# Storing v in chunks of 120 tokens, with fp32 products and the first loads moved ahead

## What was changed

- v is made in 25 chunks of 120 tokens of each half, over the boundaries of sequences, instead of 24 chunks of 125; scratch_v keeps its size, its rows now ordered by half first. Of these stores, one in six is issued by ACT, the others by SP.
- Each product of q and v is one fp32 product; the bf16 parts of x and of the weights, and the work that made them, are gone.
- ACT issues q's stores, each right after its eviction, and then the loads of the first pair, before the block ends. The attention's buffers are allocated before `phase_tokens`, which uses some of them as its own; POOL clears them early in the second block.
- A pair's loads of vf are split by half: 38 loads of a pair instead of 30. `ex` holds each half of 375 queries in 12 blocks of 32 (384), 768 in all as before.

```diff
+VCH = 120
+NVC = TC // VCH
+HBLK = -(-HALF // 32)
+HPAD = 32 * HBLK
+NBLK = 2 * HBLK
+NLOADS = 2 + 4 + 4 * HALF_NH + 4 * HALF_NH
...
-            qs = [sbuf(inner, f"qs{k}", [128, L]) for k in range(4)]
-            vs = [sbuf(inner, f"vs{k}", [CH, 2, 2 * NH * D]) for k in range(3)]
+            qs = [at.qx[1][:, k, :] for k in range(NQS)]
+            vs = [at.flat_ext(0, 0, VCH)[:, k * 2048:(k + 1) * 2048].rearrange("p (h c) -> p h c", h=2) for k in range(NVS)]
...
+            def on_act(c):
+                return c % 6 == 5
+            def chunks(b):
+                return range(b * NVC // B, (b + 1) * NVC // B)
...
+            rows_v = scratch_v.rearrange("(h c p) d -> c p h d", h=2, p=VCH)
...
-                    rows_v = scratch_v.rearrange("(b h k p) c -> b k p h c", b=B, h=2, k=PARTS)
-                    for b in range(B):
-                        for p in range(HP):
-                            n = b * HP + p
-                            sp.wait_ge(q_made, n + 1)
-                            sp.dma_start(scratch_qk[n, :, :], qs[n % NQS][:, :]).then_inc(q_stored[n % NQS], 16)
-                        for k in range(PARTS):
-                            c = b * PARTS + k
+                    for c in range(NVC):
+                        if not on_act(c):
                             sp.wait_ge(v_made, 2 * c + 2)
-                            sp.dma_start(rows_v[b, k], vs[c % NVS][:, :, :]).then_inc(v_stored[c % NVS], 16)
+                            sp.dma_start(rows_v[c], vs[c % NVS]).then_inc(v_stored[c % NVS], 16)
...
                         for p in range(HP):
                             n = b * HP + p
                             if n >= 2:
                                 pe.wait_ge(q_made, n - 1)
-                            for k, (i, j) in enumerate(PRODUCTS):
-                                for h in range(2):
-                                    mm = pe.matmul(pq[n % 2][:, h, 0:HALF], wp[i][64 * h:64 * h + 64, p * 128:(p + 1) * 128],
-                                                   xp[j][64 * h:64 * h + 64, b * HALF:(b + 1) * HALF],
-                                                   start=(k == 0), stop=(k == len(PRODUCTS) - 1))
+                            for h in range(2):
+                                mm = pe.matmul(pq[n % 2][:, h, 0:HALF], w32[64 * h:64 * h + 64, p * 128:(p + 1) * 128],
+                                               xt[64 * h:64 * h + 64, b * HALF:(b + 1) * HALF], start=True, stop=True)
...
-                                for k, (i, j) in enumerate(PRODUCTS):
-                                    for h in range(2):
-                                        mm = pe.matmul(pv[f][0:CH, h, :], xp[j][64 * h:64 * h + 64, c * CH:(c + 1) * CH],
-                                                       wp[i][64 * h:64 * h + 64, (1 + f) * 512:(2 + f) * 512],
-                                                       start=(k == 0), stop=(k == len(PRODUCTS) - 1))
+                                for h in range(2):
+                                    mm = pe.matmul(pv[f][0:VCH, h, :], xt[64 * h:64 * h + 64, c * VCH:(c + 1) * VCH],
+                                                   w32[64 * h:64 * h + 64, (1 + f) * 512:(2 + f) * 512],
+                                                   start=True, stop=True)
...
+                    def store_v(b):
+                        for c in chunks(b):
+                            if on_act(c):
+                                act.wait_ge(v_made, 2 * c + 2)
+                                act.dma_start(rows_v[c], vs[c % NVS]).then_inc(v_stored[c % NVS], 16)
+                    def store(n):
+                        act.wait_ge(q_made, n + 1)
+                        act.dma_start(scratch_qk[n, :, :], qs[n % NQS]).then_inc(q_stored[n % NQS], 16)
...
                     for b in range(1, B):
                         q(b)
+                        store_v(b - 1)
+                    act.wait_ge(prepared, 1)
+                    act.wait_ge(xs_stored, 16)
+                    act.wait_ge(ks_stored, 96)
+                    for k in range(HP):
+                        act.wait_ge(q_stored[k], 16)
+                    for k in range(NVS):
+                        act.wait_ge(v_stored[k], 16 * len(range(k, -(-HALF // VCH), NVS)))
+                    at.load_pair(act, 0, 0, 0, scratch_x, scratch_qk, scratch_ks, scratch_v)
+                    store_v(B - 1)
...
-                vec.memset(ex[0][:, :], 0.0)
...
-                vec.memset(vf[1][:, :, :], 0.0).then_inc(vset, 1)
-                vec.wait_ge(vset, 1)
```

More of the change, by code:

```diff
@@ L26 @@
 NG = NT // GROUP
-NBLK = -(-L // 32)
-LBLK = L - 32 * (NBLK - 1)
+HBLK = -(-HALF // 32)
+HPAD = 32 * HBLK
+NBLK = 2 * HBLK
+LBLK = HALF - 32 * (HBLK - 1)
 RING = 6
@@ L37 @@
 SUB = EC // CH
+NLOADS = 2 + 4 + 4 * HALF_NH + 4 * HALF_NH
+NQS, NVS = HALF_NH, 3
+VCH = 120
+NVC = TC // VCH
 PRODUCTS = ((0, 0), (0, 1), (1, 0), (1, 1), (0, 2), (2, 0))
@@ L55, in made_before, with __init__, flat_ext, load_pair @@
     return sum(on_scalar(j) == scalar for j in range(k))
+class Attention:
+    def __init__(self, ctx, sbuf, semaphore):
+        self.qx = [sbuf(ctx, f"qx{k}", [128, HALF_NH, L]) for k in range(2)]
+        self.xs = [sbuf(ctx, f"xs{k}", [128, 2, HALF]) for k in range(2)]
+        self.ksum = [sbuf(ctx, f"ksum{k}", [128, L], BF16) for k in range(2)]
+        self.vb = [sbuf(ctx, f"vb{k}", [128, NT, D]) for k in range(2)]
+        self.vf = [sbuf(ctx, f"vf{k}", [128, NBLK, D]) for k in range(2)]
+        self.ex = [sbuf(ctx, f"ex{k}", [128, 32 * NBLK]) for k in range(2)]
+        self.ext = [sbuf(ctx, f"ext{k}", [128, NBLK, 2, GROUP, ROWS]) for k in range(2)]
+        self.pair_in = [semaphore(ctx, f"pair_in{k}") for k in range(2)]
+        self.xs_stored = semaphore(ctx, "xs_stored")
+        self.ks_stored = semaphore(ctx, "ks_stored")
+        self.q_stored = [semaphore(ctx, f"q_stored{k}") for k in range(NQS)]
+        self.v_stored = [semaphore(ctx, f"v_stored{k}") for k in range(NVS)]
+    def flat_ext(self, k, lo, hi):
+        return self.ext[k][lo:hi, :, :, :, :].rearrange("p k h t r -> p (k h t r)")
+    def load_pair(self, queue, n, b, g, scratch_x, scratch_qk, scratch_ks, scratch_v):
+        into = self.pair_in[g]
+        queue.dma_start(self.ksum[g][0:3 * HALF_NH, :], scratch_ks[3 * HALF_NH * g:3 * HALF_NH * (g + 1),
+                                                                   bass.ds(b * L, L)]).then_inc(into, 16)
+        queue.dma_start(self.xs[g][:, 0, :], scratch_x[:, bass.ds(b, 1), :].rearrange("p o c -> p (o c)")).then_inc(into, 16)
+        for dup in range(2):
+            for k in range(2):
+                queue.dma_start(self.qx[g][64 * dup:64 * dup + 64, k:HALF_NH:2, :],
+                                scratch_qk[bass.ds(n * 2, 2), 64 * k:64 * k + 64, :]
+                                .rearrange("o p c -> p o c")).then_inc(into, 16)
+        for j in range(HALF_NH):
+            head = HALF_NH * g + j
+            cols = slice(NH * D + head * D, NH * D + head * D + D)
+            for h in range(2):
+                row = b * HALF + h * TC
+                p0 = 32 * j + ROWS * h
+                queue.dma_start(self.vb[g][p0:p0 + ROWS, 0:NT - 1, :],
+                                scratch_v[bass.ds(row, ROWS * (NT - 1)), cols]
+                                .rearrange("(t p) d -> p t d", p=ROWS)).then_inc(into, 16)
+                queue.dma_start(self.vb[g][p0:p0 + LROWS, NT - 1, :],
+                                scratch_v[bass.ds(row + ROWS * (NT - 1), LROWS), cols]).then_inc(into, 16)
+        for j in range(HALF_NH):
+            head = HALF_NH * g + j
+            cols = slice(head * D, head * D + D)
+            for h in range(2):
+                row = b * HALF + h * TC
+                queue.dma_start(self.vf[g][32 * j:32 * j + 32, h * HBLK:(h + 1) * HBLK - 1, :],
+                                scratch_v[bass.ds(row, 32 * (HBLK - 1)), cols]
+                                .rearrange("(t p) d -> p t d", p=32)).then_inc(into, 16)
+                queue.dma_start(self.vf[g][32 * j:32 * j + LBLK, (h + 1) * HBLK - 1, :],
+                                scratch_v[bass.ds(row + 32 * (HBLK - 1), LBLK), cols]).then_inc(into, 16)
@@ L78, in build, with phase_tokens @@
         select = sbuf(whole, "select", [128, 128], BF16)
-        phase_tokens(nc, A, sbuf, psum, semaphore, hx, oacc, window, select, scratch_x, scratch_qk, scratch_ks, scratch_v)
-        phase_attend(nc, sbuf, psum, semaphore, oacc, window, select, scratch_x, scratch_qk, scratch_ks, scratch_v)
+        with ExitStack() as middle:
+            at = Attention(middle, sbuf, semaphore)
+            phase_tokens(nc, A, sbuf, psum, semaphore, at, hx, oacc, window, select, scratch_x, scratch_qk, scratch_ks, scratch_v)
+            phase_attend(nc, sbuf, psum, semaphore, at, oacc, window, select, scratch_x, scratch_qk, scratch_ks, scratch_v)
         phase_feed(nc, A, out, sbuf, psum, semaphore, hx, oacc)
```

(143 more changed lines are left out.)

34 lines of the change are left out of this document (2 added, 32 removed).

## The computation

```python
h = token_mixer(x)                                    # [8, 750, 64]
x = layernorm(h)
v = (x @ wqv_w.T + wqv_b).reshape(b, t, 3 * 8, 64)    # q, vf, vb
q, vf, vb = v[:, :, :8], v[:, :, 8:16], v[:, :, 16:]
k = x[:, :, None, :] * wk[None, None]
a[b, s, t, h] = -sum_w |q[b, s, h, w] - k[b, t, h, w]| / sqrt(64)
a = softmax(concat([a, 0], axis=1), axis=1)[:, :t]    # over s, one zero added
bf = einsum('bsdh,bshw->bdhw', a, vf)
bb = einsum('bdsh,bshw->bdhw', a, vb)
o = (bf + bb).sum(axis=2)                             # over heads
h = h + x + (o * sigmoid(1.702 * o)) @ fanin_w.T + fanin_b
h = h + routed_ffn(layernorm(h))
```

## Where the time went without the edit

| what | before |
| --- | --- |
| median of three runs | 8835.77 us |
| profiled execution: time, span | 8840.05 us, 8838.3 us |
| PE matmul busy | 8627.4 us (98%) |
| ACT busy | 7726.5 us (87%) |
| DVE busy | 7247.7 us (82%) |
| score products on PE (L760) busy | 7871.3 us |
| idle time of PE just before L760, ended by DVE's rows | 18.4 us |
| idle time of ACT before its rows (L812), ended by PE | 617.5 us |

### One profiled run, no edit

One profiled execution on the slowest core, in us unless ns is written; L12 is line 12 of the kernel. 1 busy time (PEld: TensorE's weight loads), 2 busy tenths in 40 slices (PEclk: granted clock), 3 DMA queues, 4 the chain that ended last, 5 costly groups with the idle time before them and its releaser, 6 DMA issues. The chain is left out here.

```text
span 8838.3 us, 249843 instructions
## 1 busy us (share of the span) xinstructions
PE 8627.4 (98%) x112446; PEld 6978.5 (79%) x112446; DVE 7247.7 (82%) x5644; ACT 7726.5 (87%) x3721; POOL 54.9 (1%) x32
## 2 busy tenths in 40 slices
PE   7499999999999999999999999999999999999989
PEld 3269897999958797787878797799968789788963
DVE  3388888888888888888888888888888888888863
ACT  2299999999999999999999999999999999999965
POOL 1000000000000000000000000000000000000000
PEclk8799999999999999999999999999999999999989
DMA  2410100101010010100000000100001010100000
GB/s 77 127 17 2 17 2 2 17 2 17 2 17 2 2 17 2 17 2 17 2 10 9 2 17 2 17 2 17 2 2 17 2 17 2 17 2 2 2 12 8
DMA packets 134868, 114.33 MB, mean 13 GB/s; under 512 B 110953, under 2 KB 114473, under 8 KB 133529
## 3 DMA queue, kind: packets, MB, share of 16 engines
q1 hardware_dynamic: 133792, 98.00, 5.4%
HBM read 57.74 MB, written 40.22 MB: 11 GB/s over the span
## 5 line engine op out<-in xcount | busy, mean ns | idle before, releaser
L760 PE MATMUL sc<-ring,window 128*32 128x375 f32 x96000 | 7871.3, 479 | 18.4 <-DVE ring L888 18.4
L812 ACT ACTIVATE ring<-qx,xs 128x3000 f32<-128x3000 f32 x2624 | 7176.7, 2791 | 618.4 <-PE sc L760 617.5
L760 PEld LDWEIGHTS sc<-ring,window 128*32 128x32 f32 x96000 | 6243.2, 110 | 1297.4 <-issue 296.7
L888 DVE TENSOR_SCALAR ring<-qx,xs 128x3000 f32<-128x3000 f32 x3376 | 6129.6, 1836 | 1052.0 <-PE sc L760 994.8
L830 DVE COPY sc<-kept 128x750 f32<-128x750 f32 x385 | 361.6, 939 | 77.0 <-ACT ex L797 53.5
L727 PEld LDWEIGHTS acc<-ext,vf 128*32 128x32 f32 x9408 | 370.0, 109 | 34.2 <-issue 6.9
L714 PE MATMUL acc<-ex,vb 128*32 128x375 f32 x3088 | 385.8, 478 | 1.5 <-DVE ex L845 1.5
L727 PE MATMUL acc<-ext,vf 128*32 128x128 f32 (+1 forms) x9408 | 377.5, 270 | 0.2 <-DVE ext L853 0.2
L853 DVE STREAM_TRANSPOSE ext<-ex 128x768 f32<-128x768 f32 x385 | 374.1, 972 | 0.6
L797 ACT ACTIVATE ex<-sc 128x750 f32<-128x750 f32 x385 | 297.9, 774 | 5.6 <-PE sc L760 5.6
L714 PEld LDWEIGHTS acc<-ex,vb 128*32 128x32 f32 x3088 | 210.5, 108 | 45.6 <-issue 10.5
(11 more groups left out here) (180 smaller groups left out, 954.6 us busy)
## 6 DMA issues: line engine op xcount, KB each, us to landing
scratch_v<-vs SPq DMA_DIRECT2D x24, 1000.0 KB
qx<-scratch_qk SPq DMA_DIRECT2D x64, 375.0 KB
scratch_qk<-qs SPq DMA_DIRECT2D x32, 375.0 KB, 14.1
vb<-scratch_v SPq DMA_DIRECT2D x128, 92.0 KB
vf<-scratch_v SPq DMA_DIRECT2D x64, 184.0 KB
xs<-scratch_x SPq DMA_DIRECT2D x16, 187.5 KB
vb<-scratch_v SPq DMA_DIRECT2D x128, 1.8 KB
scratch_x<-xt SPq DMA_DIRECT2D x1, 1500.0 KB, 5.0
```

The costliest lines, as they stand in the source:

```text
L760: mm = pe.matmul(bank[32 * j:32 * j + 32, h, 0:HALF], window[:, HALF_NH * g + j, ROWS - 1 - i:3 * ROWS - 1 - i], ring[:, slot, j, h * HALF ...
L812: act.activation(flat(ring[:, (HALF * g + k) % RING, :, :]), flat(qx[g][:, :, :]), ACT.Abs, bias=xs[g][:, 1, k:k + 1], scale=0.5).then_inc ...
L888: vec.tensor_scalar(flat(ring[:, (HALF * g + k) % RING, :, :]), flat(qx[g][:, :, :]), xs[g][:, 0, k:k + 1], xs[g][:, 1, k:k + 1], ALU.max, ...
```

## A guess before measuring

It took the making of v to be bound by its stores and the attention by PE's score products; savings of 118 + 10 + 13 + 14 = 155 us gave 8681 us, range 8640 to 8730.

## Timing with the edit

Run time went down by 1.5%.

The kernel after takes 8705.81 us (median of four, 8702.39 to 8707.34) against 8835.88 us: 130.1 us less, ratio 0.985 with a 95% interval of 0.9838 to 0.9863. It lies within the range forecast (8640 to 8730), 25 us above the forecast of 8681. The profiled spans are 8700.6 us and 8838.3 us.

The account below looks back on a forecast made before the run.

Parts of the forecast that it names:

- the stage that makes q and v: Before the attention: limited by transfers, DVE's evictions and PE, it was to take 110 us instead of 228, saving 118 us.
- 120 lines might reach only half the engines: In v's stores: the case given for a smaller gain, called likelier than a slower kernel; no size of its own.
- The path: Gain before the attention's first row; the attention itself bound by PE's score products, which do not change.
- The wider scaling: In the attention: the added scaling work falls on DVE, which waits for PE; no time was put on it.
- strongest way to a slower kernel: Attention rows slowed 3% by padded layout or moved buffers, about 240 us of 8070, ending near 8920 us; slower 0.03.
- The sum: Whole kernel: stage 118, bf16 parts 10, clearing 13 and hidden loads 14 us, together 155 us saved.
- that of the transfers: In making q and v: 37 MB at 377 GB/s, about 98 us, one of three limits of similar size.
- 22 us of loads: Before the first row: about 14 of 22 us hide under the last chunks, as ACT issues 38 loads one after another.
- The 13 us of clearing: Between the making of v and the first row: the clearing leaves the path, saving 13 us.
- Dropping the bf16 parts: Ahead of the products of q and v: lets them begin some 10 us earlier.

## Review

### Why the prediction was right, and where its sizes were off

**The main cause is the number of lines in v's stores.** A line is one token's partition of a chunk. The prediction said that the stage that makes q and v waits for its stores, and that stores of 125 lines use only a part of the DMA engines. With the stores of the kernel before cut into 120 and 5 lines, and nothing else changed, the kernel took 8734.0 us, 103 us less. With 125 lines put back into the changed kernel it took 8820.0 us, 114 us more than the 8705.8 us of the whole change. The line count alone is thus 103 of the 130 us, and without it the rest of the change gains 17 us. The cause is not that smaller or more stores help: cut into 124 lines and 1 the kernel took 8887.9 us, 50 us slower than before. In the traces the stores of 125 lines moved at about 131 GB/s with 3 tenths of the DMA engines busy, those of 124 at about 105 GB/s with 2 tenths, and with 120 lines the stretch ran at 294 GB/s and 0.91 busy. That 120 lines might reach only half the engines, as the prediction feared, did not come true.

**The path was read rightly.** The prediction held that the attention would keep its pace, because there VectorE and ScalarE wait for TensorE; its score products took 479 ns before and after. The wider scaling, 614 ns instead of 607 ns on VectorE, cost nothing that shows. The forecast's strongest way to a slower kernel, rows slowed by 3% through the padded layout or the moved buffers, did not happen. The gain lies ahead of the first row, where it was put: ScalarE's first row starts at 271.2 us instead of 410.9.

**The sum was 155 us, measured were 130; two terms were too large.** In the profiled pair the first row comes 139.6 us earlier: 18.2 us because v starts earlier, 108.3 us in the stage that makes v, 13.0 us of clearing and 0.1 us of loads, against 10, 118, 13 and 14 us in the prediction.

- The stage was put at 110 us from v's first product, instead of 228. It took 120.0 us to the last eviction (128.64 to 248.67 us). The 228 us were counted until every store had landed (146.83 to 375.15 us). Counted so, the stage took 124.0 us in the kernel before with stores of 120 and 5 lines, and 127.7 us in the changed kernel with the first loads moved behind the stores. The mis-sized term is that of the transfers: 37 MB at 377 GB/s, 98 us, a rate got by dividing 147 GB/s by the share of 0.39. At a share of 0.91 the engines moved 294 GB/s, which by the same division is 294 / 0.91 = 323 GB/s; at 294 GB/s the 37 MB take 126 us. The rate of a part-used set of DMA engines did not scale to the full set; no run shows what held it below.
- Of 22 us of loads, 14 were to hide under the last chunks. From the last eviction to the first row the changed kernel still needs 22.6 us. With the loads moved back behind the stores this stretch was 27.4 us, so the early issue hides about 5 us at most, and the kernel's time with it moved back, 8709.3 us, is not clearly apart. ScalarE does come to the loads 14 us before the last eviction ends, at 234.7 us, after its last store of q. But while the DMA engines are still busy with stores the issues are slow: the four loads of q took 8.31 us to issue instead of 2.91 us, and the last of the 38 loads was issued only at 266.2 us, which also kept the block from ending. That the full DMA engines slow the issuing is read from these times; no run changed it by itself.

**Two terms held or were low.** The 13 us of clearing on VectorE left the path as said. Dropping the bf16 parts was to bring 10 us; from the start of the second block to the first eviction of v the profiled executions show 32.9 to 35.4 us in four kernels without the parts and 46.1 to 48.4 us in three with them, about 12 us. Half of that is one wait of VectorE, told in the last section. Together with the 3.5 us of the early loads these terms add up to about 28 us, as an estimate, and 8734.0 - 8705.8 = 28 us is what the rest of the change gains on top of stores of 120 lines; neither the clearing nor the parts were put back by themselves. Why the same rest gains only 17 us beside stores of 125 lines stays open. The second block started anywhere from 96.9 to 100.2 us in the seven profiled executions, early and late in both forms of the kernel. In the profiled pair that is 3.1 us, one reason why it shows more (137.7 us) than the medians (130.1 us).

**The second queue brought nothing measurable.** The prediction gave it no term, and rightly: with all stores issued by SyncE in turn the kernel took 8706.5 us. The fp32 products were not taken out by themselves in a run; the kernel with bf16 products and stores of 120 and 5 lines had 91% DMA share at 310 GB/s, so the products' length was not what bounded that stage.

### What to carry to other kernels

When an engine waits for stores while the DMA share is low and steady (0.3 here, in slices that hold one kind of transfer), look at the number of lines of that transfer before adding queues: stores cut into 120 and 5 lines instead of 125 were worth 103 us here, a cut into 124 and 1 cost 50 us, and a second queue brought nothing. With the share at 0.9 this stage was bound by its bytes, and issuing 38 loads early into it hid about 5 us of them at most instead of 14; price such loads at what is left after the stage. A rate extrapolated from a share of 0.39 to full use was too high by a sixth (377 against 323 GB/s).

### What the runs showed of the hardware that was not expected

The small step from 125 to 124 lines slows the stores from about 131 to 105 GB/s, while with 120 lines the whole stage moves 294 GB/s. So neither an even number of lines nor one closer to 128 helps by itself.

In the kernel before, one of VectorE's six subtractions that make the last of the bf16 parts took ten times as long as the others, beside an addition on GpSimd. (It did so in both kernels before with cut stores too, 6.98 us each time.) Timelines of VectorE and of GpSimd:

```profile
125.66 0.67 DVE L579 TENSOR_TENSOR sq<-xt,xp 128x500 f32<-128x500 f32 x1
126.25 6.98 DVE L584 TENSOR_TENSOR xp<-sq,xp 128x500 bf16<-128x500 f32 x1
133.15 0.67 DVE L579 TENSOR_TENSOR sq<-xt,xp 128x500 f32<-128x500 f32 x1
```

```profile
125.82 6.87 POOL L490 TENSOR_TENSOR hx<-ht,xt 128x3000 f32<-128x3000 f32 x1 [25.52 <-DVE xt L574]
```

The 6.98 us end 0.54 us after GpSimd's 6.87 us do. The changed kernel has no such operation there, and its evictions of v beside GpSimd's later subtraction (131.41 us, 5.88 us long) took their usual 1.2 us; those have one operand in PSUM. The Trainium skill, page "SBUF — State Buffer", section "SBUF: two separate sides", says that a VectorE operation with two SBUF inputs and a GpSimd operation that reads SBUF exclude each other for a whole instruction; both traces agree, though no run here moved GpSimd's addition by itself.
